# Deeper gathers and a re-ordered routing part in a gated long-convolution and expert kernel

## The chip, the core and the metric

The kernel runs on one core of a Trainium2 chip. The metric is the device time of one execution in microseconds (us). TensorE multiplies matrices, VectorE and ScalarE work on rows of 128 partitions, GpSimd does the same from SBUF and issues the indexed transfers, SyncE issues the plain ones. The rows call them PE, DVE, ACT, POOL and SP; PEld is TensorE's loading of the stationary operand.

## The reference

Two gated layers over x of shape (8, 128, 256). The first is a long convolution with 16 heads of 8 rows, the second a mixture of 32 experts over 1024 rows of 256 with a shared expert beside it.

```python
# layer 1, k = v = ctx, q = layernorm(x), 16 heads h of 8 rows, L = 256
kv  = einsum('bhil,bhjl->bijhl', k_, v_)
y   = irfft(rfft(kv, n=2L) * rfft(ssm_kernel, n=2L))[..., :L]
out = einsum('bijhl,bhil->bjhl', y + kv * D, q_)
x   = x + tanh(g_xattn) * out
# layer 2, inp = layernorm(x), T = 1024 rows, E = 32, K = 4, CAP = 128, F = 176, FS = 704
h   = w_norm * inp * rsqrt(mean(inp**2) + 1e-6)
w, sel = top_k(softmax(h @ w_router), 4)
# each expert takes its first 128 rows in order; slot = rank of the row among those that chose it
y_e = (silu(h_e @ w_gate[e]) * (h_e @ w_up[e])) @ w_down[e]
moe = sum over the 4 choices of w * y_e[slot]     # 0 where slot >= 128
sh  = sigmoid(h @ w_shared_gate) * ((silu(h @ sw_gate) * (h @ sw_up)) @ sw_down)
x   = x + tanh(g_ffn) * (inp + moe + sh)
```

## The kernel before

Each engine has one list of instructions, written out by hand, and waits on semaphores; nothing is planned at run time. The lists are the blocks `sp`, `pool`, `act`, `dve` and `pe` in `build`.

**Attention units.** The batch is cut into two halves of four (g = 0, 1), the heads into four chunks of four. A unit is one head of one half, 32 in all. The products of row pairs (`product`, L249, three per half and chunk) are made by VectorE for the first chunk and by GpSimd for the seven others. TensorE convolves them with the head's Toeplitz matrix (`unit`, L839 and L840) into a ring of four banks, after GpSimd has added the skip weight to the matrix's diagonal (`add_skip`, L276). VectorE multiplies by the query (`unit_mul`, L568 and L570) and sums over eight rows (`unit_sum`, L578); nine of the sums are on GpSimd instead (`sum_unit`). The queries are normalised by ScalarE (`normalise`, L391), transposed by TensorE (`prepare_T`, L823) and copied by ScalarE (`transposed_out`, L396).

**Routing.** When a half's 16 units are done, its rows go through `out_T`, `add_out`, `out_stats`, `out_ask`, `roots`, `norms`, `rows` (normed rows z), `rows_T` and `rows_T_out` to `logits` (L870). `choose` (L624 to L634) finds the four best experts and a 0/1 table `chosen`; `ranks` counts by matmuls who came first; `place` (L642 to L648) makes one-hots of the slots; `slot_rows` on TensorE turns them into a table of rows per expert, which `slot_rows` on VectorE writes as indices (L655). For the first half this runs among the units of the second half; for the second half after the last unit.

**Shared expert.** 704 hidden columns are six chunks per half. A chunk is a gate and an up product of six matmuls each (`sh_gu`, L915, each operand split in a high and a low part by `stage`, `stage_lo` and `low_part`), a silu (`sh_silu`, ScalarE), a product (`sh_mul`, VectorE) and four matmuls down (`sh_dn`, L928). The first half's six stand between the last unit and the experts, the second half's after the experts.

**Experts.** GpSimd gathers the rows of expert e into one of RX = 4 buffers (`gather`, L320), as soon as the transpose of expert e - 4 is done, and scatters results from one of RY = 4 (`scatter`, L325). In its list gather s + RX stands before scatter s - 2. TensorE, step by step: transposes of expert t + 1 (L979), gate/up of t (L991), down of t - 2 (L1012), transposes of t - 1 (L1003). Weights come in pairs of experts into seven slots, asked for by SyncE when an earlier pair is through.

## Time and profile before

| | |
|---|---|
| median of the runs shown | 249.23 us (248.54 to 255.82, 3 runs) |
| the profiled execution | 248.18 us, its span 246.0 us |
| TensorE | busy 197.6 us (80%), mean granted clock 0.924 of full |
| VectorE, GpSimd, ScalarE | busy 127.0, 123.6 and 79.8 us |
| DMA | 42.59 MB, 173 GB/s over the span |

Times in the trace run from the start of the span. A row of work gives start, duration and what was done; in brackets stands how long the engine was idle just before it and what ended that. A matmul row's duration is modelled and overlaps the next one's, so distances between starts are the safer measure. The granted clock is a share of 2.4 GHz: 1.00 over a stretch is the upper level throughout, 0.5 the lower (1.2 GHz).

### The profile page before, as it was taken

To read this page: it belongs to the slowest core of one execution; us is meant where nothing else is said; L and a number is where in the kernel's file an instruction comes from. 1 tells how busy PE (TensorE), PEld (TensorE's weight loads), DVE (VectorE), ACT (ScalarE), POOL (GpSimd) and SP (SyncE) were. 2 spreads that over 40 slices of the span, in tenths; PEclk is the share of its full clock that TensorE was granted. 3 is DMA by queue.
4 is the path that set the end of the run, shared out by engine and by line. 5 is a ranking of instruction groups with operands and counts; after the bars stand their busy time and mean duration, and the time that the engine had idled before them with its cause. 6 is when DMAs were issued, how large, how long until landed. Compare 5 with 4: busy or idle time off the path is not lost.

```text
span 246.0 us, 3011 instructions
## 1 busy us (share of the span) xinstructions
PE 197.6 (80%) x900; PEld 148.6 (60%) x900; DVE 127.0 (52%) x347; ACT 79.8 (32%) x187; POOL 123.6 (50%) x143
## 2 busy tenths in 40 slices
PE   0295888659708689999996969878888999899992
PEld 0172555437507477787774747666666777688871
DVE  2459999997995628521433221313131323135885
ACT  2934360035300371501343322424332444361100
POOL 3599699567448041420357373757574774410000
PEclk9999999967955957999998897999999999999997
DMA  6999993000059970110239495888883322139902
GB/s 143 360 391 344 334 385 141 4 1 0 1 171 306 287 264 24 31 57 0 64 104 308 135 296 188 236 282 239 275 246 103 107 89 70 52 120 354 312 15 85
DMA packets 21119, 42.59 MB, mean 173 GB/s; under 512 B 3062, under 2 KB 14267, under 8 KB 21104
## 3 DMA queue, kind: packets, MB, share of 16 engines
q1 hardware_dynamic: 17456, 34.05, 42.9%
q0 software_dynamic: 3072, 8.08, 10.4%
q10 hardware_dynamic: 576, 0.27, 0.5%
q8 instruction: 7, 0.11, 0.2%
q14 instruction: 8, 0.07, 0.1%
HBM read 32.22 MB, written 10.49 MB: 174 GB/s over the span
## 4 chain that ended last, share of the span: by engine, by line
PE 48%; DVE 18%; DMA 18%; POOL 6%; issue 6%; ACT 3%; SPq 0%; DVEq 0%; POOLq 0%
DMA toep<-z_scratch,row_of 15%; PE bank L915 12%; PE bank L991 9%; PE bank L928 8%; PE bank L1012 6%; DVE prod L568 3%; DMA toep<-in_L_xattn_ssm_kernel 3%; PE bank L839 3%; POOL kv L249 3%; DVE prod L570 3%; PE bank L979 2%; PE bank L870 2%; DVE oT L578 2%; POOL y_scratch L325 2%; DVE slot_hot L648 1%
## 5 line engine op out<-in xcount | busy, mean ns | idle before, releaser
L325 POOL DMA_INDIRECT y_scratch<-toep,row_to x32 | 32.6, 1018 | 31.0 <-ACT toep L462 23.7
L839 PE MATMUL bank<-kv,toep 128*128 128x384 f32 x64 | 29.5, 545 | 21.5 <-POOL toep L276 11.6
L320 POOL DMA_INDIRECT toep<-z_scratch,row_of x32 | 31.3, 977 | 25.3 <-PE bank L979 12.8
L709 DVE TENSOR_TENSOR act_u<-act_g,bank 128x176 f32<-128x176 f32 x32 | 10.8, 337 | 54.2 <-ACT act_g L456 54.2
L991 PE MATMUL bank<-wgu,xeT 128*128 128x352 f32 x80 | 28.2, 476 | 0.0
L915 PE MATMUL bank<-xs_hi,sgu_hi 128*128 128x512 f32 (+1 forms) x48 | 21.5, 448 | 7.1 <-DVE xs_lo L687 7.1
L839 PEld LDWEIGHTS bank<-kv,toep 128*128 128x128 f32 x64 | 10.6, 200 | 25.8 <-issue 24.5
L249 POOL TENSOR_TENSOR kv<-ctxT 128x512 f32<-128x512 f32 x21 | 25.4, 1233 | 0.1
L928 PE MATMUL bank<-sdn,sa 128*128 128x256 f32 (+1 forms) x96 | 24.7, 404 | 0.0
L568 DVE TENSOR_TENSOR prod<-bank,qT 128x128 f32<-128x128 f32 x64 | 19.7, 386 | 5.7 <-ACT qT L396 5.7
L696 DVE TENSOR_TENSOR sa<-kv,bank 128x512 f32<-128x512 f32 (+1 forms) x12 | 8.1, 685 | 27.0 <-PE bank L915 13.6
L1012 PE MATMUL bank<-wdn,toep 88*128 88x256 f32 x80 | 21.1, 386 | 1.0 <-DVE toep L715 1.0
L979 PE MATMUL bank<-ident,toep 128*128 128x128 f32 x64 | 13.9, 300 | 9.9 <-DMA toep<-z_scratch,row_of 9.9
L928 PEld LDWEIGHTS bank<-sdn,sa 128*128 128x128 f32 (+1 forms) x96 | 18.9, 201 | 3.5 <-issue 0.3
L715 DVE COPY toep<-bank 88x256 f32<-88x256 f32 x32 | 13.5, 421 | 13.8 <-PE bank L1003 13.8
L570 DVE TENSOR_TENSOR prod<-bank,qT 128x256 f32<-128x256 f32 x32 | 20.0, 626 | 0.0
L1012 PEld LDWEIGHTS bank<-wdn,toep 88*128 88x128 f32 x80 | 15.4, 195 | 6.7 <-DVE toep L715 1.5
L915 PE MATMUL bank<-xs_hi,sgu_lo 128*128 128x512 f32 (+1 forms) x48 | 19.5, 406 | 0.0
L915 PE MATMUL bank<-xs_lo,sgu_hi 128*128 128x512 f32 (+1 forms) x48 | 19.4, 405 | 0.0
L456 ACT ACTIVATE act_g<-bank 128x176 f32<-128x176 f32 x32 | 10.2, 318 | 27.4 <-PE bank L991 27.4
L840 PEld LDWEIGHTS bank<-kv,toep 128*128 128x128 f32 x64 | 13.0, 204 | 9.5 <-issue 1.8
L462 ACT ACTIVATE toep<-bank 128x256 f32<-128x256 f32 x32 | 12.3, 384 | 19.8 <-PE bank L1012 19.8
(112 smaller groups left out, 337.3 us busy)
## 6 DMA issues: line engine op xcount, KB each, us to landing
wgu<-in_w_gate_up SPq DMA_DIRECT2D x10, 704.0 KB
kv<-in_w_gate_up SPq DMA_DIRECT2D x6, 704.0 KB
y_scratch<-zeros SPq DMA_DIRECT2D x1, 4096.0 KB, 24.9
kv<-y_scratch SPq DMA_DIRECT2D x8, 512.0 KB, 7.6
wdn<-in_L_ffn_w_down SPq DMA_DIRECT2D x10, 352.0 KB
kv<-in_L_ffn_w_down SPq DMA_DIRECT2D x6, 352.0 KB
toep<-in_L_xattn_ssm_kernel SPq DMA_DIRECT2D x4, 512.0 KB, 9.2
z_scratch<-z SPq DMA_DIRECT2D x2, 512.0 KB, 7.4
```

Source lines behind the costliest of these rows:

```text
L249: eng.tensor_tensor(kv[:, (g * HC + hc) % KR, n * LO * LO:(n + 1) * LO * LO].rearrange("p (i j) n -> p i j n", i=LO), rows.unsqueeze(2).br ...
L320: nc.gpsimd.indirect_dma_start(xe[:, e % RX], None, z_dram, bass.IndirectOffsetOnAxis(ap=row_of[:, e:e + 1], axis=0)).then_inc(in_xe[e % R ...
L325: nc.gpsimd.indirect_dma_start(y_dram, bass.IndirectOffsetOnAxis(ap=row_to[:, e:e + 1], axis=0), ye[:, e % RY], None, bounds_check=TOPK * ...
L568: V.tensor_tensor(to[:, 0:LO, :, n * LO:(n + 1) * LO].rearrange("p j n i -> p j i n"), o[:, n * LO:(n + 1) * LO], q[:, n * LO:(n + 1) * LO ...
L570: V.tensor_tensor(to[:, LO:HD].rearrange("p j n i -> p j i n"), o[:, LO:].rearrange("p i j n -> p j i n"), q.unsqueeze(1).broadcast_to((P, ...
L715: V.tensor_copy(aT[:, e % 2].rearrange("p c t -> p (c t)"), bank[4 + e % 2][0:HALF, 0:2 * P]).then_inc(at_ready, 1)
L839: T.matmul(o, toep[:, h, 0:P], pairs, start=True, stop=False)
L915: last = T.matmul(to[v % 2][0:m], sgu[w][:, n, c, i * P:i * P + m], xs[a][:, c], start=(c == 0 and k == 0), stop=(c == 1 and k == 2))
L928: last = T.matmul(B_ACC[j // 2][:, (j % 2) * D:(j % 2 + 1) * D], sa[0:m, v % 2, j * P:(j + 1) * P], sdn[0:m, i], start=(i == 0 and j % 2 = ...
L979: last = T.transpose(bank[2 + e % 2][:, c * P:(c + 1) * P], xe[:, e % RX].rearrange("p (d c) -> p c d", c=2)[:, c], ident[:])
L991: last = T.matmul(bank[u][:, 0:2 * F].rearrange("p (n f) -> p n f", n=2), xeT[:, u, c], slot_gu(e // 2 % SLOTS)[:, u, :, c], start=(c == 0 ...
L1012: last = T.matmul(bank[7][:, 0:D], aT[:, e % 2, c], slot_dn(e // 2 % SLOTS)[:, e % 2, c], start=(c == 0), stop=(c == 1))
```

## The change

- Eight row buffers for gathers instead of four.
- The query part comes first at the start, is shared between ScalarE and VectorE (two of the first half's four normalisations and one of its two copies go to VectorE), and TensorE transposes before unit 0. The first Toeplitz chunk is loaded and completed in two parts. VectorE makes the products of two chunks of the first half instead of one.
- GpSimd sums eight units instead of nine. The counting of the first half's choices goes from VectorE to two GpSimd additions, the second half's to two VectorE additions.
- ScalarE copies the logits and the first half's ranks to SBUF; `choose` and `place(0)` read the copies. `ranks(0)` stands behind the last unit, `place(0)` behind the second half's norms.
- Shared chunk 0 stands in TensorE's list behind unit 29, chunk 1 directly behind the last unit and the ranks; their products stand on VectorE before and behind the last unit's work. The other chunks and the down products are spread among the second half's routing steps, two chunks cut into gate and up.

Semaphore declarations, the copy's buffer and some context are left out.

```diff
-    RX, RY = 4, 4
+    RX, RY = 8, 4
...
-on_pool = (8, 11, 14, 17, 20, 23, 25, 27, 29)
+on_pool = (8, 11, 14, 16, 19, 22, 25, 28)
...
 def _(sp):
...
-    sp.dma_start(toep[:, 0:QH], ker[:, 0:QH]).then_inc(in_toep[0], 16)
+    sp.dma_start(toep[:, 0:2], ker[:, 0:2]).then_inc(in_toep[0], 16)
+    sp.dma_start(toep[:, 2:QH], ker[:, 2:QH]).then_inc(in_toep[1], 16)
...
-        sp.dma_start(toep[:, n * QH:(n + 1) * QH], ker[:, n * QH:(n + 1) * QH]).then_inc(in_toep[n], 16)
+        sp.dma_start(toep[:, n * QH:(n + 1) * QH], ker[:, n * QH:(n + 1) * QH]).then_inc(in_toep[n + 1], 16)
...
+def halves(g):
...
+    return slot_hot[:, QB * g:QB * (g + 1)].rearrange("p b k s -> p (b k s)").bitcast(F32)[:, 0:QB * 2 * E].rearrange(
+        "p (b k e) -> p b k e", b=QB, k=2)
...
-    def add_skip(hc):
-        pool.wait_ge(in_toep[hc], 16)
-        pool.wait_ge(diag_ready, QH * (hc + 1))
-        heads = slice(QH * hc, QH * (hc + 1))
+    def add_skip(n):
+        pool.wait_ge(in_toep[n], 16)
+        heads = slice(2 * n, 2 * n + 2) if n < 2 else slice(QH * (n - 1), QH * n)
+        pool.wait_ge(diag_ready, heads.stop)
...
+    def count_choices(g):
...
+        bs = slice(QB * g, QB * (g + 1))
+        two = halves(g)
+        pool.wait_ge(onehot_ready, g + 1)
+        nc.gpsimd.tensor_tensor(two, onehot[:, :, 0:2], onehot[:, :, 2:4], ALU.add).then_inc(paired, 1)
+        pool.wait_ge(paired, 1)
+        with nc.allow_low_precision(reason="counts of at most one"):
+            nc.gpsimd.tensor_tensor(chosen[:, bs], two[:, :, 0], two[:, :, 1], ALU.add).then_inc(chosen_ready, 1)
...
     add_skip(0)
-    for hc in range(1, HC):
+    add_skip(1)
+    add_skip(2)
+    for hc in range(2, HC):
         pairs(0, hc, (0, 1, 2))
-        add_skip(hc)
-    pool.wait_ge(skip_added, HC)
+        add_skip(hc + 1)
+    pool.wait_ge(skip_added, HC + 1)
     pairs(1, 0, (0, 1, 2))
     sum_unit(8)
     pairs(1, 1, (0, 1))
...
     pairs(1, 2, (0,))
     sum_unit(14)
     pairs(1, 2, (1, 2))
-    sum_unit(17)
-    pairs(1, 3, (0, 1))
-    sum_unit(20)
-    pairs(1, 3, (2,))
+    sum_unit(16)
+    pairs(1, 3, (0, 1, 2))
+    sum_unit(19)
     low_part(0)
-    sum_unit(23)
     low_part(1)
+    sum_unit(22)
+    low_part(2)
+    low_part(3)
     sum_unit(25)
-    low_part(2)
-    sum_unit(27)
-    low_part(3)
-    sum_unit(29)
+    count_choices(0)
+    sum_unit(28)
     scale_rows(0)
     token_numbers(0)
     scale_rows(1)
...
     def normalise(g):
...
-        for b in range(QB * g, QB * (g + 1)):
+        for b in range(QB * g, QB * g + (GB if g == 0 else QB)):
...
     def transposed_out(g):
-        for lb in range(NB):
+        for lb in range(NB if g else 1):
...
+    def logits_out(g):
+        act.wait_ge(logits_done, g + 1)
+        A(arg[:, QB * g:QB * (g + 1), 0:NR], B_LOG[:, 0:QB * 64].rearrange("p (b n) -> p b n", b=QB)[:, :, 0:NR],
+          ACT.Copy).then_inc(log_copied, 1)
...
+    def ranks_out():
+        act.wait_ge(rank_done, 1)
+        A(rank_sb[:], B_RANK[:, 0:QB * 64].rearrange("p (b n) -> p b n", b=QB)[:, :, 0:E], ACT.Copy).then_inc(rank_copied, 1)
...
     act.wait_ge(in_skip, 16)
     diagonal(0)
     root(0)
+    normalise(0)
     diagonal(1)
-    normalise(0)
+    transposed_out(0)
     diagonal(2)
-    transposed_out(0)
     diagonal(3)
     root(1)
     act.wait_ge(in_gates, 32)
...
     rows_T_out(0, 0)
     rows_T_out(0, 1)
     stage(0)
+    logits_out(0)
     base(0)
     choice_numbers(0)
+    ranks_out()
+    sh_silu(0)
+    sh_silu(1)
+    A(primed[:, 1:2], primed[:, 0:1], ACT.Sqrt)
     roots(1)
     rows(1)
     rows_T_out(1, 0)
     rows_T_out(1, 1)
-    sh_silu(0)
-    sh_silu(1)
+    sh_silu(2)
+    logits_out(1)
+    sh_silu(3)
     choice_numbers(1)
+    act.wait_ge(log_copied, 2)
     A(half_tanh[:], arg[:, :, E], ACT.Tanh, scale=0.5).then_inc(half_ready, 1)
-    sh_silu(2)
     base(1)
-    sh_silu(3)
     sh_silu(4)
...
     def unit_mul(v):
...
-        if h == 0:
-            dve.wait_ge(t_out, NB * (g + 1))
+        if h == 0 and g:
+            dve.wait_ge(t_out, 1 + NB)
+        elif h == 0:
+            dve.wait_ge(t_out, 1)
+            dve.wait_ge(t_out_dve, 1)
...
     def choose(g):
-        dve.wait_ge(logits_done, g + 1)
-        if g:
-            dve.wait_ge(tok_hot_ready, g)
-            dve.wait_ge(k_hot_ready, TOPK * g)
...
-        log = B_LOG[:, 0:QB * 64].rearrange("p (b n) -> p b n", b=QB)
+        dve.wait_ge(log_copied, g + 1)
+        log = arg[:, qs]
...
-        step(V.tensor_copy(arg[:, qs, 0:NR], log[:, :, 0:NR]))
...
-        step(V.tensor_tensor(onehot[:], expert_no[:].unsqueeze(1).unsqueeze(1).broadcast_to((P, QB, TOPK, E)),
-                             topi[:, qs, 0:TOPK].unsqueeze(3).broadcast_to((P, QB, TOPK, E)), ALU.is_equal))
-        settle()
-        with nc.allow_low_precision(reason="counts of at most one"):
-            V.tensor_reduce(chosen[:, qs], onehot[:].rearrange("p b k e -> p b e k"), AX.X, ALU.add).then_inc(chosen_ready, 1)
+        if g:
+            dve.wait_ge(tok_hot_ready, 1)
+            dve.wait_ge(k_hot_ready, TOPK)
+        V.tensor_tensor(onehot[:], expert_no[:].unsqueeze(1).unsqueeze(1).broadcast_to((P, QB, TOPK, E)),
+                        topi[:, qs, 0:TOPK].unsqueeze(3).broadcast_to((P, QB, TOPK, E)), ALU.is_equal).then_inc(onehot_ready, 1)
+        if g:
+            two = halves(1)
+            dve.wait_ge(onehot_ready, 2)
+            step(V.tensor_tensor(two, onehot[:, :, 0:2], onehot[:, :, 2:4], ALU.add))
+            settle()
+            with nc.allow_low_precision(reason="counts of at most one"):
+                V.tensor_tensor(chosen[:, qs], two[:, :, 0], two[:, :, 1], ALU.add).then_inc(chosen_ready, 1)
...
     def place(g):
-        dve.wait_ge(rank_done, g + 1)
...
+        if g:
+            dve.wait_ge(rank_done, 2)
+            rank = B_RANK[:, 0:QB * 64].rearrange("p (b n) -> p b n", b=QB)
+        else:
+            dve.wait_ge(rank_copied, 1)
+            dve.wait_ge(chosen_ready, 1)
+            rank = rank_sb[:]
...
-        rank = B_RANK[:, 0:QB * 64].rearrange("p (b n) -> p b n", b=QB)
...
     def arguments():
+        dve.wait_ge(log_copied, 2)
...
     def sh_y(g):
-        dve.wait_ge(sdn_done, CH * (g + 1))
+        dve.wait_ge(acc_done, g + 1)
...
+            if j == 2:
+                dve.wait_ge(sdn_done, CH * (g + 1))
...
+    def normalise():
+        dve.wait_ge(rq_ready, 1)
+        for b in range(GB, QB):
+            V.tensor_scalar(q_sb[:, b], x_sb[:, b], rq[:, b:b + 1], nbq[:, b:b + 1], ALU.mult,
+                            ALU.add).then_inc(q_ready_dve, 1)
...
+    def transposed_out():
+        dve.wait_ge(t_in, 2)
+        V.tensor_copy(qT[:, 0, :, QB:2 * QB], PREP[1][:].rearrange("p (b n) -> p n b", b=QB)).then_inc(t_out_dve, 1)
...
     dve.wait_ge(in_ctx[0], 16)
     product(V, 0, 0, 0, kv0_ready)
     q_scales(0)
+    normalise()
     product(V, 0, 0, 1, kv0_ready)
     product(V, 0, 0, 2, kv0_ready)
-    dve.wait_ge(consts, 6)
+    transposed_out()
+    dve.wait_ge(in_ctx[1], 16)
+    product(V, 0, 1, 0, kv0_ready)
+    product(V, 0, 1, 1, kv0_ready)
     for v in range(LAST):
         g, n = divmod(v, UNITS)
         unit_mul(v)
         if v:
             unit_sum(v - 1)
         if g == 0:
-            if n == 1:
+            if n == 0:
+                product(V, 0, 1, 2, kv0_ready)
+            if n == 3:
                 q_stats(2)
-            if n == 2:
+            if n == 4:
                 q_ask(1)
-            if n == 3:
+            if n == 5:
                 q_scales(1)
             if n == 6:
                 dve.wait_ge(tanh_ready, 1)
...
                 out_ask(0)
             if n == 5:
                 norms(0)
+            if n == 9:
+                stage_lo(0)
             if n == 10:
                 choose(0)
-            if n == 12:
-                place(0)
-            if n == 13:
-                stage_lo(0)
+            if n == 14:
+                sh_mul(0)
     unit_sum(LAST - 1)
...
+    sh_mul(1)
     add_out(2)
     out_stats(2)
     add_out(3)
     out_stats(3)
     out_ask(1)
     norms(1)
-    sh_mul(0)
-    sh_mul(1)
+    place(0)
+    sh_mul(2)
     choose(1)
+    sh_mul(3)
     place(1)
     slot_rows()
-    sh_mul(2)
     arguments()
-    sh_mul(3)
     shared_gate()
     sh_mul(4)
...
     def prepare_T(g):
-        pe.wait_ge(q_ready, QB * (g + 1))
+        if g:
+            pe.wait_ge(q_ready, GB + QB)
+        else:
+            pe.wait_ge(q_ready, GB)
+            pe.wait_ge(q_ready_dve, GB)
...
     def unit(v):
...
-        if g == 0:
-            pe.wait_ge(skip_added, hc + 1)
-            pe.wait_ge(kv_ready, 3 * hc) if hc else pe.wait_ge(kv0_ready, 3)
+        if v < 2:
+            pe.wait_ge(skip_added, 1)
+        elif g == 0:
+            pe.wait_ge(skip_added, hc + 2)
+        if g == 0 and hc < 2:
+            pe.wait_ge(kv0_ready, 3 * (hc + 1))
...
-            pe.wait_ge(kv_ready, 3 * (HC + hc))
+            pe.wait_ge(kv_ready, 3 * (g * HC + hc - 1))
...
-            pe.wait_ge(t_out, NB * Q)
+            pe.wait_ge(t_out, 1 + NB)
...
-            pe.wait_ge(chosen_ready, 1)
+            pe.wait_ge(log_copied, 1)
...
-            pe.wait_ge(slot_hot_ready, 1)
+            pe.wait_ge(rank_copied, 1)
...
     def slot_rows(g):
+        pe.wait_ge(log_copied, 2)
...
-    def sh_gu(v):
+    def sh_gu(v, parts=(0, 1)):
...
-            pe.wait_ge(t_out, NB * Q)
+            pe.wait_ge(t_out, 1 + NB)
...
-        for n, to, done in ((0, B_GATE, gate_done), (1, B_UP, up_done)):
+        for n in parts:
+            to, done = ((B_GATE, gate_done), (B_UP, up_done))[n]
...
+            if i == CH - 1 and j == 1:
+                last.then_inc(acc_done, 1)
...
-    unit(0)
...
-    for v in range(1, LAST):
+    for v in range(LAST):
...
-        if v == 10:
+        if v == 11:
...
                 rows_T(1)
             if n == 11:
                 logits(0)
-            if n == 14:
-                ranks(0)
...
-    sh_gu(0)
+            if n == 13:
+                sh_gu(0)
...
+    ranks(0)
+    sh_gu(1)
     out_T(2)
     out_T(3)
-    sh_gu(1)
+    sh_gu(2)
+    sh_gu(3)
     rows_T(2)
     rows_T(3)
+    sh_dn(0)
     logits(1)
-    sh_dn(0)
+    sh_dn(1)
+    sh_gu(4, (0,))
     ranks(1)
+    sh_gu(4, (1,))
+    sh_dn(2)
     slot_rows(0)
-    sh_gu(2)
+    sh_gu(5, (0,))
     slot_rows(1)
-    sh_dn(1)
-    sh_gu(3)
-    sh_dn(2)
-    sh_gu(4)
+    sh_gu(5, (1,))
...
-    sh_gu(5)
```

## Rows read from the trace of the kernel before

**Rows 1.** Busy time by stretch: start:end, length, then each engine's time; PEclk, DMA, GB/s
```profile
15.14:77.46 62.32, 43.92 (x179) 29.40 (x178) 60.14 (x167) 17.48 (x34) 46.73 (x56) 0.87 0.53 175
77.46:118.34 40.88, 37.22 (x209) 29.81 (x208) 16.65 (x51) 12.08 (x26) 10.12 (x12) 0.86 0.38 119
118.34:214.28 95.94, 85.01 (x383) 64.28 (x382) 26.74 (x69) 34.74 (x95) 57.59 (x58) 0.96 0.57 178
```

**Rows 2.** Timeline of TensorE, expert loop: start, duration, line, operation
```profile
121.39 1.35 PE L991 MATMUL bank<-wgu,xeT 128*128 128x352 f32 x4
...
133.80 2.55 PE L991 MATMUL bank<-wgu,xeT 128*128 128x352 f32 x4
...
198.55 1.35 PE L991 MATMUL bank<-kv,xeT 128*128 128x352 f32 x4
...
206.07 1.35 PE L991 MATMUL bank<-wgu,xeT 128*128 128x352 f32 x4
```

**Rows 3.** Who waited for whom: us in total, times, longest us
```profile
PE bank L979 <- DMA toep<-z_scratch,row_of: 9.9, 5, 2.1
```

**Rows 4.** The gathers' line, L320
```profile
DMA to landing us min/median/max: 2.7/6.4/7.4
```

**Rows 5.** Timeline of GpSimd, expert loop
```profile
197.26 1.02 POOL L325 DMA_INDIRECT y_scratch<-toep,row_to  x1 [0.30 <-issue]
...
198.59 0.98 POOL L320 DMA_INDIRECT toep<-z_scratch,row_of  x1 [0.30 <-issue]
```

**Rows 6.** The scatters' line, L325
```profile
DMA to landing us min/median/max: 2.3/2.7/6.4
```

**Rows 7.** Busy time by stretch, experts while weights are loaded
```profile
126.00:186.00 60.00, 50.10 (x221) 37.63 (x220) 15.20 (x38) 20.77 (x56) 38.08 (x38) 0.94 0.78 242
```

**Rows 8.** Timeline of the start
```profile
8.14 1.28 DVE L249 TENSOR_TENSOR kv<-ctxT 128x512 f32<-128x512 f32 x2
...
8.89 2.06 ACT L391 ACTIVATE q_sb<-x_sb,nbq,rq 128x256 f32<-128x256 f32 x4
...
12.70 1.67 PE L823 MATMUL bank<-ident,q_sb 128*128 128x128 f32 x8
...
15.14 0.63 DVE L568 TENSOR_TENSOR prod<-bank,qT 128x128 f32<-128x128 f32 x2 [5.72 <-ACT qT L396]
```

**Rows 9.** Timeline, unit 25 on TensorE and a function table load on ScalarE
```profile
52.91 1.62 PE L839 MATMUL bank<-kv,toep 128*128 128x384 f32 x2 [2.65 <-DVE prod L570]
...
88.50 1.28 ACT L444 ACT_TABLE_LOAD   x1
```

**Rows 10.** Timeline of VectorE: variances and choice of both halves
```profile
50.59 1.19 DVE L599 TENSOR_SCALAR rv_in<-mv 128x4 f32<-128x4 f32 x1
...
61.74 0.49 DVE L624 MAX8 top<-bank 128x8 f32<-128x32 f32 x4 [1.47 <-PE bank L870]
...
63.98 1.05 DVE L634 TENSOR_REDUCE chosen<-onehot 128x128 bf16<-128x512 f32 x1
...
83.48 0.16 DVE L599 TENSOR_SCALAR rv_in<-mv 128x4 f32<-128x4 f32 x1
```

**Rows 11.** Busy time by stretch, from the start to the end of place(0)
```profile
67.36:71.46 4.10, 0.02 (x1) 0.00 (x0) 4.03 (x6) 0.00 (x0) 1.93 (x2) 0.65 0.29 82
```

**Rows 12.** Chain of waits: start, us, engine, line, number
```profile
17.18 0.49 DVE oT L578
...
74.46 5.04 PE bank L915 x12
79.50 0.45 PE bank L853 x4
...
88.54 3.62 PE bank L870 x16
...
105.25 1.73 PE bank L928 x8
106.98 2.73 PE bank L915 x12
```

More of the change, by code:

```diff
@@ L82, in build @@
         hot = sb("hot", [P, B, TOPK, 2, E], F16)
+        rank_sb = sb("rank_sb", [P, QB, E])
         row_of = sb("row_of", [P, E], I32)
@@ L142, in build @@
         in_x = [sem(f"in_x{i}") for i in range(3)]
-        in_toep = [sem(f"in_toep{i}") for i in range(HC)]
+        in_toep = [sem(f"in_toep{i}") for i in range(HC + 1)]
         in_w = [sem(f"in_w{i}") for i in range(SLOTS)]
@@ L150, in build @@
             "pool_step consts tanh_ready wr_ready split_hi split_lo")
-        dve_step, ve_ready, sd_ready, rq_ready, q_ready, t_in, t_out, diag_ready, skip_added = sems(
-            "dve_step ve_ready sd_ready rq_ready q_ready t_in t_out diag_ready skip_added")
+        dve_step, ve_ready, sd_ready, rq_ready, q_ready, q_ready_dve, t_in, t_out, t_out_dve, diag_ready, skip_added = sems(
+            "dve_step ve_ready sd_ready rq_ready q_ready q_ready_dve t_in t_out t_out_dve diag_ready skip_added")
         kv_ready, kv0_ready, unit_done, unit_read, oT_ready, oT_shared, halved, oT_out, x1_ready = sems(
@@ L162, in build @@
             "xs_hi_ready xs_ready gate_done up_done ssilu_done sa_ready sdn_done sy_read")
-        added = sem("added")
+        added, acc_done, log_copied, rank_copied, onehot_ready, paired = sems(
+            "added acc_done log_copied rank_copied onehot_ready paired")
         B_OUT = B_XT = (bank[7], bank[3])
```

## The prediction

> **What bounds the kernel now.** I read the stages first (busy time by stretch), then in each stage the chain of waits, then the timeline of the engine that the chain names. Three stretches matter [rows 1]: the attention units from the first unit product on VectorE (15.14) to the last unit sum (77.46), the routing and shared part from there to the first gate/up product of expert 0 (118.34), and the 32 experts up to 214.28. In the first VectorE is busy 60.1 of 62.3 us: it sets the pace. In the second TensorE is busy 37.2 of 40.9 us, at a mean granted clock of 0.86. In the third TensorE is idle for 10.9 of 95.9 us.
>
> The experts first. In steady running gate/up products follow each other at (206.07 - 198.55) / 3 = 2.507 us. Expert 2's starts at 121.39 and expert 30's at 206.07: 28 steps in 84.68 us where 28 x 2.507 = 70.2, so **14.5 us are lost** [rows 2]. Five waits of the row transposes for a gather, 9.9 us together, are most of it [rows 3]; after some of them the clock is at its lower level and four products take 2.55 instead of 1.35 us [rows 2]. A gather lands 2.7 to 7.4 us after its issue, the median is 6.4 [rows 4], and with four row buffers it is issued behind the scatter of three experts earlier, about three steps (7.5 us) before it is needed. The scatter ahead of it on GpSimd takes 1.02 and 0.30 us of issue, the gather itself 0.98 [rows 5]: the lead is all used up.
>
> **Part 1, eight gathers ahead.** The gather of expert e now waits for the transpose of e-8, so it is issued seven steps (17.5 us) ahead; less 1.3 us for the scatter before it and 7.4 us for the slowest landing, over 8 us stay spare. The 14.5 us go. What is late next: GpSimd's own pair of issues, 0.98 + 0.30 + 1.02 + 0.30 = 2.60 us [rows 5] a step against TensorE's 2.507, which drifts 0.09 us a step, at most 2.2 us over the 24 steps that still gather; the four result buffers allow a scatter 10.0 us from ready to landed and it needs 1.3 + 6.4 (the slowest landing [rows 6]) + 2.2 = 9.9 at the very worst, and usually far less, as the drift is only whole when the weights are through. The transfers: a step moves half of a weight pair (704 + 352 KB by the shapes), one gather and one scatter of 128 KB, 803 kB in 2.507 us = 320 GB/s; the stretch with weights ran 242 GB/s at a busy share of 0.78 [rows 7], so some 310 at full share. Weights so slip by about 3% over 18 steps (1.5 us), and are asked for 11 steps before use: free. The four additional gathers in front cost 4 x 1.28 us of GpSimd while TensorE still has shared chunks: free. **-14.5.**
>
> **Part 2, the start ("queries first").** VectorE sits idle for 5.72 us before the first unit product, for the query copy [rows 8]. The chain in it: four normalisations on ScalarE (2.06), unit 0 on TensorE, eight transposes (1.67), two copies. Now ScalarE does two normalisations, straight after the scales (8.2 + 1.0 = 9.3), the transposes come before unit 0 (11.1), each engine copies one half (11.8), then VectorE makes two products of chunk 1 (0.64 each, from the 1.28 for two [rows 8]): 13.1, while unit 0, at the lower clock like unit 25 (1.62 and about 0.64 [rows 9]), ends near 13.4. Bounds: 13.1, and 15.14 if it gains nothing. I take 14.0, because of the next point: -1.1. The split of the first kernel chunk in two moves one DMA issue on SP (about 0.4 us) ahead of the others; they land long before use.
>
> **Part 3, chunk 1's products on VectorE.** One of the three lies within the units (+0.64). Both sources are in SBUF, with GpSimd working on SBUF beside it. The trace shows what that can do: a 4-element operation that takes 0.16 us by itself took 1.19 while GpSimd ran a product [rows 10]. Bounds for the third product: 0 and one GpSimd product (1.2) of waiting; I take 0.4, so +1.0, and 0.6 went into the start above. The Trainium skill ("SBUF — State Buffer", Who interferes with whom) says that a VectorE instruction with two SBUF inputs and a GpSimd one that reads SBUF exclude each other for a whole instruction, which speaks against this step; taken to its end (each of three products behind a whole GpSimd one) it would add an estimated 2.6 us, giving 222.7. [...]
>
> **Part 4, VectorE's load in the units.** The first half's placing (one-hots by rank) leaves: 4.10 us [rows 11]. Its counting reduce goes to GpSimd: 1.05 us [rows 10]. The wait of 1.47 us for the logits [rows 10] goes too, but the low-part operation now stands at unit 25 and waits for the same transposes and copies one unit (1.5 us) earlier: I put a wait of equal length there, net 0, bounds -1.5 and +1.5. One unit sum more on VectorE: +0.49 [rows 12]. The first shared product (512 elements, like the 0.64 above): +0.64.
>
> New is a **wait in front of that product**, with the last unit's product and two sums queued behind it. It needs ScalarE's silu, which stands behind ScalarE's copy of the ranks, which wait for TensorE behind the last unit. From unit 29: unit 29 (1.2 at full clock), a shared chunk (2.73 [rows 12]), units 30 and 31 (2.4, half of what the lower clock takes), ranks (0.7), copy and silu (0.9) and the function table load between them (1.28 [rows 9]) = 9.2 us. VectorE has 7.6 us to do in the same time: the choice without the reduce (2.1) and the units 26 to 30 that it trails by, 5.5. So it waits 1.6; at the lower clock (5.04 for the chunk [rows 12], 2.3 a unit) some 6. TensorE has little idle time from unit 25 on, so I take 1.6; bounds 0 and 6. Sum of the attention: -1.1 + 1.0 - 4.1 - 1.05 + 0 + 0.49 + 0.64 + 1.6 = **-2.5.**
>
> **Part 5, routing and shared part.** Now TensorE's list is dense, chunks and down products filling the stretches in which it waited for the norms, the choice and the placing. Its work from the last sum to expert 0, at full clock: four chunks of 2.73 = 10.9, six down products of 1.73 = 10.4, logits 1.8 (half of the 3.62 at the lower clock), 16 transposes at 0.45 per four = 1.8 [rows 12], ranks and row sums 1.7 and expert 0's transposes 0.65 (estimates), 0.6 of waiting for the normed rows and 0.5 of hand-overs: 28.4. I add 1.5 for running at the lower clock after the 2 us in which it waits for the last sum (the 1.2 us of [rows 2] and a little): 29.9 against 40.88 [rows 1], **-11.0.** The gain is 4.8 us of two chunks (one now inside the units, one beside their last 2 us and the wait above), some 3 us of idle time and 3 us of lower clock. What must stay hidden: the choice (3.2) lies beside a down product and half a chunk, placing (3.8) beside a chunk half, a down product and the first row sums, and the first half's placing beside two chunks. The first gather is issued with 5.0 us of TensorE work still ahead of the first transposes, and needs 1.2 + 2.8.
>
> The tail after the experts is untouched (31.7 us); the earlier release of two of its last four additions is behind other VectorE work: 0. **Sum:** 248.18 (the profiled execution; its span is 246.0) - 14.5 - 2.5 - 11.0 = **220.2 us**. That execution lies 1.05 us under the median of the runs shown, 249.23.
>
> **Rivals.**
> *Transfers take the gathers' place as the limit* (0.12): at 320 GB/s asked and 310 seen, gathers queue behind weights and half of the stalls return. For it: all five stalls lie in the stretch with weights. Against: a lead of 17.5 us. 220.2 + 7 = 227.
> *The interlacing does not pack* (0.17): the wait before the shared product is 6 us (+4.4), and idle time and low clock stay as they are (+3 +1.7): 229. For it: clock 0.86 [rows 1] and a chunk at 5.04. Against: more continuous work on TensorE than before.
> *The lock at every product* (0.08): three waits of 1.2 us where 1.0 us in all is taken [rows 10], 222.7, inside the range. Against: the two products of VectorE before took 0.64 us each [rows 8].
> *All covers hold* (0.13): no lock, no wait at the low part or at the shared product, no clock loss: -1.0 - 1.5 - 1.6 - 1.5 - 0.6 = 214.
> *Slower* (0.03): scatters share one queue with up to eight gathers in flight. If a scatter lands over 8.7 us after its issue, ScalarE waits for a result buffer in every step and the pace is a quarter of ready-to-landed. With 12.3 us to land it is (1.3 + 12.3) / 4 = 3.4 us, and 32 steps cost 28.6 us more: 249; above that the kernel is slower. The longest landing so far was 6.4 [rows 6].
> *The deeper ring does nothing* (0.02): the stall is the transfer itself; 234.7.
>
> **Numbers.** Forecast 0.45, at 220; its own range is 216 to 225. The range 213 to 231 takes in the better case, the two that give back part, and the bounds of the start, the locks and the waits. Faster by over 2% (below 244.2; about what a measurement here can tell from no change): 0.94, all cases but the slower one and a mixture of the bad ones; within 2%: 0.03; slower: 0.03.
>
> **What would show it.** Part 1: no idle time of TensorE before the row transposes and steps of 2.51 us throughout; wrong if scatter landings or a wait for result buffers appear. Part 4: the last unit sum at 75 us; a wait of VectorE for the silu of chunk 0, 1 to 2 us long. Part 5: expert 0 some 30 us after the last unit sum, clock at 1.00 from the second chunk on. Wrong if TensorE shows gaps over 1 us there, or a chunk of 5 us.

## The result and the profile after

The changed kernel takes 217.9 us (median of four runs, 217.49 to 219.79) where the kernel before took 248.88 on the same chip (four runs, 245.75 to 255.82): **ratio 0.8807, 95% interval 0.8704 to 0.891**. The forecast was 220.0 (213 to 231). All ratios, and the medians of the experiments below, leave out runs that lay more than 1.5% above the fastest of their kernel. The profiled execution is one of 217.74 us with a span of 215.7, 30.3 less than before.

Busy time by stretch, the same three stages as [rows 1] (start:end, length, then PE, PEld, DVE, ACT, POOL, PEclk, DMA, GB/s), and a stretch of the experts while weights are loaded, as [rows 7]:

```profile
15.99:74.51 58.52, 47.03 (x192) 31.84 (x191) 55.86 (x166) 20.86 (x37) 45.70 (x53) 0.91 0.66 208
74.51:102.78 28.27, 28.05 (x191) 23.09 (x192) 20.47 (x57) 10.98 (x25) 10.76 (x11) 1.00 0.37 117
102.78:184.31 81.53, 80.50 (x383) 62.07 (x382) 25.96 (x67) 34.30 (x95) 57.64 (x58) 1.00 0.64 210
...
108.00:156.00 48.00, 48.00 (x233) 37.37 (x232) 15.58 (x40) 21.40 (x59) 37.03 (x37) 1.00 0.89 292
```

The stages are 3.8, 12.6 and 14.4 us shorter; the start is 0.85 us later, and the stretch after 184.31 is 0.3 shorter. In routing TensorE is busy 28.05 of 28.27 us and in the experts 80.50 of 81.53, both at clock 1.00, where the clock was 0.86 and 0.96 [rows 1]. TensorE shows no idle time in the 48 us of the last row.

TensorE in the expert loop, to be held against [rows 2]; here the row transposes (L1054) show no wait in brackets:

```profile
113.13 0.40 PE L1054 MATMUL bank<-ident,toep 128*128 128x128 f32 x2
113.36 1.35 PE L1066 MATMUL bank<-wgu,xeT 128*128 128x352 f32 x4
...
115.64 0.40 PE L1054 MATMUL bank<-ident,toep 128*128 128x128 f32 x2
115.87 1.35 PE L1066 MATMUL bank<-wgu,xeT 128*128 128x352 f32 x4
```

The gathers' line (L338, as [rows 4]):

```profile
DMA to landing us min/median/max: 2.7/4.7/6.8
```

The scatters' line (L343, as [rows 6]):

```profile
DMA to landing us min/median/max: 2.3/4.6/6.7
```

And from who waited for whom (us in total, times, longest):

```profile
ACT toep L490 <- DMA y_scratch<-toep,row_to: 4.3, 4, 1.4
```

The five waits of [rows 3] are gone. A new one has appeared on ScalarE, four times for a result buffer; TensorE shows no idle time beside it. By the median the gathers land sooner than before (4.7 us against 6.4 [rows 4]) and the scatters later (4.6 against 2.7 [rows 6]).

VectorE between the last units, with the two waits that the forecast named (in brackets), the product of shared chunk 0 (L741) and the first half's placing, now behind the norms:

```profile
61.62 1.28 DVE L732 TENSOR_TENSOR xs_lo<-xnT,xs_hi 128x1024 fp32r<-128x1024 f32 x1 [1.45 <-ACT xs_hi L445]
...
71.72 0.69 DVE L741 TENSOR_TENSOR sa<-kv,bank 128x512 f32<-128x512 f32 x1 [0.48 <-ACT kv L472]
...
79.93 0.69 DVE L686 TENSOR_TENSOR slot_hot<-onehot,rank_sb 128x512 f32<-128x512 f32 x1
80.65 0.69 DVE L688 TENSOR_REDUCE pos<-slot_hot 128x16 f32<-128x512 f32 x1
81.37 2.89 DVE L692 TENSOR_TENSOR slot_hot<-slot_no,pos 128x1024 f16<-128x1024 f32 x2
```

TensorE in the routing part: transposes of the last unit's rows, chunks, then the normed rows (L931), a down product (L1000) and the logits (L940), with a wait of 0.16 where the kernel with the old order has over 5 (e11 below):

```profile
74.57 1.09 PE L923 MATMUL bank<-ident,oT 128*128 128x128 f32 x8 [1.76 <-DVE oT L614]
75.42 0.48 PE L987 MATMUL bank<-xs_hi,sgu_hi 128*128 128x512 f32 x1
...
81.77 0.74 PE L931 MATMUL bank<-ident,z 128*128 128x128 f32 x4 [0.16 <-ACT z L425]
82.35 1.89 PE L1000 MATMUL bank<-sdn,sa 128*128 128x256 f32 x8
84.08 1.87 PE L940 MATMUL bank<-wr,xnT 128*128 128x33 f32 x16
```

### The profile page after: what moved, and what is told of

Same layout as the page of the kernel before. It is cut to its first block, busy times and chain, and to the rows that moved or that the text cites. A ratio compares the mean times of both kernels' runs of the same rounds, so it can differ in the third digit from the quotient of the medians.

```text
span 215.7 us, 3022 instructions
## 1 busy us (share of the span) xinstructions
PE 188.1 (87%) x900; PEld 143.0 (66%) x900; DVE 130.9 (61%) x352; ACT 81.2 (38%) x190; POOL 123.3 (57%) x140
## 3 DMA queue, kind: packets, MB, share of 16 engines
q0 software_dynamic: 3072, 8.08, 11.8%
## 4 chain that ended last, share of the span: by engine, by line
PE 70%; DVE 9%; POOL 9%; ACT 4%; issue 4%; DMA 3%; ACTq 0%; DVEq 0%; POOLq 0%
PE bank L1066 18%; PE bank L1087 13%; PE bank L987 11%; PE bank L1000 8%; POOL kv L257 7%; PE bank L909 6%; PE bank L1054 4%; PE bank L1078 3%; DMA skip_sb<-in_L_xattn_D 3%; PE bank L910 3%; POOL toep L284 2%; PE bank L940 2%; DVE x_sb L858 1%; DVE stats L626 1%; DVE prod L604 1%
## 5 line engine op out<-in xcount | busy, mean ns | idle before, releaser
L343 POOL DMA_INDIRECT y_scratch<-toep,row_to x32 | 32.3, 1009 | 16.9 <-ACT toep L490 10.4
L338 POOL DMA_INDIRECT toep<-z_scratch,row_of x32 | 31.9, 997 | 15.3 <-issue 7.9
L909 PE MATMUL bank<-kv,toep 128*128 128x384 f32 x64 | 30.9, 568 | 9.2 <-DVE prod L606 7.8
L1066 PE MATMUL bank<-wgu,xeT 128*128 128x352 f32 x80 | 27.0, 460 | 0.0
L1000 PE MATMUL bank<-sdn,sa 128*128 128x256 f32 (+1 forms) x96 | 22.7, 381 | 0.0
L257 POOL TENSOR_TENSOR kv<-ctxT 128x512 f32<-128x512 f32 x18 | 22.6, 1284 | 0.1
L762 DVE COPY toep<-bank 88x256 f32<-88x256 f32 x32 | 13.5, 421 | 13.4 <-PE bank L1078 13.4
L987 PE MATMUL bank<-xs_hi,sgu_hi 128*128 128x512 f32 (+1 forms) x48 | 20.4, 424 | 0.3 <-DVE prod L606 0.3
L909 PEld LDWEIGHTS bank<-kv,toep 128*128 128x128 f32 x64 | 11.7, 216 | 13.5 <-issue 10.2
L490 ACT ACTIVATE toep<-bank 128x256 f32<-128x256 f32 x32 | 12.3, 384 | 21.5 <-PE bank L1087 17.2
L910 PEld LDWEIGHTS bank<-kv,toep 128*128 128x128 f32 x64 | 13.6, 213 | 10.2 <-issue 3.0
L1000 PEld LDWEIGHTS bank<-sdn,sa 128*128 128x128 f32 (+1 forms) x96 | 17.8, 189 | 3.1 <-issue 0.3
L987 PE MATMUL bank<-xs_hi,sgu_lo 128*128 128x512 f32 (+1 forms) x48 | 18.8, 391 | 0.0
L910 PE MATMUL bank<-kv,toep 128*128 128x192 f32 x64 | 17.4, 357 | 0.0
L1066 PEld LDWEIGHTS bank<-wgu,xeT 128*128 128x128 f32 x80 | 13.8, 193 | 4.2
```

Source lines behind the costliest of these rows:

```text
L257: eng.tensor_tensor(kv[:, (g * HC + hc) % KR, n * LO * LO:(n + 1) * LO * LO].rearrange("p (i j) n -> p i j n", i=LO), rows.unsqueeze(2).br ...
L338: nc.gpsimd.indirect_dma_start(xe[:, e % RX], None, z_dram, bass.IndirectOffsetOnAxis(ap=row_of[:, e:e + 1], axis=0)).then_inc(in_xe[e % R ...
L343: nc.gpsimd.indirect_dma_start(y_dram, bass.IndirectOffsetOnAxis(ap=row_to[:, e:e + 1], axis=0), ye[:, e % RY], None, bounds_check=TOPK * ...
L762: V.tensor_copy(aT[:, e % 2].rearrange("p c t -> p (c t)"), bank[4 + e % 2][0:HALF, 0:2 * P]).then_inc(at_ready, 1)
L909: T.matmul(o, toep[:, h, 0:P], pairs, start=True, stop=False)
L910: T.matmul(o[:, :, QB:NC], toep[:, h, P:2 * P], pairs[:, :, 0:QB], start=False, stop=True).then_inc(unit_done, 1)
```

## The experiments

Two theories stood against each other: that the gain is the sum of separate pieces, each worth what its stage says, and that the pieces depend on each other or on something else that the change does. Ratios are to the kernel before on the same chip. The table reads three marks from each profiled execution: the first unit product on VectorE, the first `add_out` (where the first half's units have come through), the last unit sum; then the stage lengths in us. Routing runs from the last unit sum to the first gate/up product; the experts' stage is counted here to the start of the first shared chunk behind them, which makes it 0.35 us shorter than in the rows above.

| kernel | first product | add_out(0) | last sum | routing | experts |
|---|---|---|---|---|---|
| before | 15.14 | 44.36 | 77.46 | 40.88 | 95.59 |
| changed | 15.99 | 45.80 | 74.51 | 28.27 | 81.18 |
| e1, four buffers | 14.78 | 44.98 | 73.24 | 28.27 | 94.63 |
| e2, only eight buffers | 15.52 | 44.49 | 77.03 | 40.34 | 81.16 |
| e3, old start | 15.29 | 45.36 | 74.27 | 28.25 | 82.15 |
| e7, placing within the units | 15.97 | 45.74 | 79.85 | 28.26 | 81.41 |
| e11, old routing order | 16.09 | 45.90 | 74.61 | 39.23 | 81.16 |
| e12, low part later | 15.96 | 45.75 | 72.38 | 28.61 | 81.46 |
| e13, changed, once more | 15.92 | 45.72 | 75.39 | 29.39 | 81.46 |
| e14, e12 with the old start | 15.03 | 44.37 | 71.08 | 28.61 | 81.39 |
| e15, e12 once more | 14.81 | 45.02 | 71.69 | 28.61 | 81.96 |

**The ring undone (e1) and the ring alone (e2).** e1 is the changed kernel with

```diff
-    RX, RY = 8, 4
+    RX, RY = 4, 4
```

> The changed kernel with four row buffers instead of eight, all else as changed. Theory (the lead of a gather is too short with four): the 14.4 us between the two kernels' expert loops come back, 217.9 + 14.4 = 232.3 us, with idle time of TensorE before the row transposes. Rival (the re-ordered routing part, which hands the experts over earlier and with the clock up, is what removed the stalls): the loop stays at 81.5 us and the time at 218 to 220.

e2 is the kernel before with `RX, RY = 8, 4`.

> The kernel before with eight row buffers, nothing else changed. Theory: the loop goes from 95.9 to 81.5 us, all else stays: 248.9 - 14.4 = 234.5 us. Rival (transfers are the limit when the weights come in without pauses): half of it, 241 to 242 us.

Measured: e1 231.13 us, ratio 0.9322 (0.9243 to 0.9401); e2 233.1, ratio 0.9466 (0.935 to 0.9581). The product of the two, 0.882, is within the interval of the whole change's ratio, 0.8807. The ring and the rest add up, and the ring is worth 13.5 us (e1 against changed) to 14.4 (e2 against before) by the experts' stage. In e1 the stalls are back, six now. Who waited for whom in e1:

```profile
PE bank L1054 <- DMA toep<-z_scratch,row_of: 10.4, 6, 2.7
```

Two of them in TensorE's timeline of e1:

```profile
116.62 0.50 PE L1054 MATMUL bank<-ident,toep 128*128 128x128 f32 x2 [2.09 <-DMA toep<-z_scratch,row_of]
...
129.59 0.51 PE L1054 MATMUL bank<-ident,toep 128*128 128x128 f32 x2 [2.67 <-DMA toep<-z_scratch,row_of]
```

**Five buffers (e5).**

```diff
-    RX, RY = 8, 4
+    RX, RY = 5, 4
```

> The changed kernel with five row buffers. Theory (a gather is late when its lead is shorter than scatter issue plus landing): one buffer more than before is one step, 2.5 us, of lead more, about what each stall lasted, so nearly all stalls go: a loop of 81.5 to 83 us, 218 to 219.5 us. Rival (gathers queue behind the weights, and depth must cover a whole weight pair): half of the 14 us remain, 224 to 225 us.

Measured: 219.07 us, ratio 0.8816 (0.8756 to 0.8877), the whole gain. No transpose waits for a gather, though the longest landing is as long as before, 7.4 us [rows 4]. The gathers' line of e5:

```profile
DMA to landing us min/median/max: 2.7/4.6/7.4
```

One buffer more makes the lead of a gather's issue four steps, 10.0 us, against the 1.3 of the scatter ahead and 7.4 of landing: 8.7. With four buffers the lead was 7.5. The other three buffers bring nothing that shows.

**The old routing order (e11).** Chunks 0 and 1 stay early; TensorE's list behind them is as before, with ScalarE's and VectorE's lists to match (several calls on a line here):

```diff
 ranks(0); sh_gu(1); out_T(2); out_T(3)
-sh_gu(2); sh_gu(3); rows_T(2); rows_T(3); sh_dn(0); logits(1); sh_dn(1); sh_gu(4, (0,)); ranks(1)
-sh_gu(4, (1,)); sh_dn(2); slot_rows(0); sh_gu(5, (0,)); slot_rows(1); sh_gu(5, (1,)); sh_dn(3); sh_dn(4)
+rows_T(2); rows_T(3); logits(1); sh_dn(0); ranks(1); slot_rows(0); sh_gu(2); slot_rows(1)
+sh_dn(1); sh_gu(3); sh_dn(2); sh_gu(4); ...
```

> The changed kernel with the second half's routing steps in a row, as in the order of before: chunks 2 to 5 and the down products stand behind the logits, with down product 0 beside the choice, chunk 2 beside the placing. Chunks 0 and 1 stay where the change put them. Theory (the chunks fill the waits of TensorE's list for norms, choice and placing): about 6 us of idle time before the normed rows, 1.5 and 0.5 beside choice and placing, and 1 to 3 us of lower clock come back, 227 us. Rival (TensorE's work is the same in any order): 218 us.

Measured: 228.39 us, ratio 0.9181 (0.9099 to 0.9263). Routing takes 39.23 us, 10.96 more than in the changed kernel and only 1.65 less than before. The routing stretch of e11, by busy time:

```profile
74.61:113.84 39.23, 33.12 (x190) 26.98 (x191) 20.46 (x57) 12.66 (x26) 13.91 (x14) 0.78 0.32 99
```

And TensorE's timeline in it:

```profile
80.88 2.11 PE L931 MATMUL bank<-ident,z 128*128 128x128 f32 x8 [5.12 <-ACT z L425]
83.92 3.63 PE L940 MATMUL bank<-wr,xnT 128*128 128x33 f32 x16 [0.93 <-ACT xnT L438]
87.36 3.76 PE L1000 MATMUL bank<-sdn,sa 128*128 128x256 f32 x8
```

Taking two chunks (5.5 us of work at the upper clock) out of the stage saved hardly anything, because one of them, chunk 1, had covered about half of the wait for the normed rows. In the kernel before, TensorE waits 2.38 us for these rows behind that chunk:

```profile
85.50 2.11 PE L861 MATMUL bank<-ident,z 128*128 128x128 f32 x8 [2.38 <-ACT z L406]
```

With the chunk gone TensorE waits 5.12 us. The other chunk, chunk 0, took 5.04 us at the lower clock and ended at 79.50 [rows 12], 2.0 us behind the last unit sum; that is about what was saved. In e11 and in the kernel before alike, logits and down product behind the wait then run at the lower clock (logits 3.63 and 3.62 [rows 12], for 1.87 in the changed kernel). So the 10.96 us that the interlacing brings are 5.9 us of idle time (6.11 in e11 against 0.22) and 5.1 us of the same work done at the upper clock (33.12 against 28.05 us busy).

**Placing back in the units (e7).** `ranks(0)` behind unit 28 and `place(0)` in VectorE's unit 29; both leave their new places.

```diff
+                    if n == 13:
+                        place(0)
...
-            place(0)
...
+                    if n == 12:
+                        ranks(0)
...
-            ranks(0)
```

> The changed kernel with the first half's ranks and placing back among the second half's units (ranks behind unit 28, placing on VectorE behind unit 29). Theory (VectorE sets the pace of the units, and behind the norms the placing is covered by two shared chunks on TensorE): the last unit sum 3.3 us later (3.8 for the placing, less the 0.5 us wait for chunk 0's silu), the routing stage unchanged, 221 us. Rival (the units are paced by other things, the placing filled idle time): 218 us.

Measured: 223.74 us, ratio 0.9009 (0.8945 to 0.9074); the attention stage is 5.4 us longer, where 3.3 was expected. The placing takes 5.5 us there (70.10 to 75.56), more than the 4.10 that it took before [rows 11]. VectorE and GpSimd in e7:

```profile
70.10 1.17 DVE L686 TENSOR_TENSOR slot_hot<-onehot,rank_sb 128x512 f32<-128x512 f32 x1
71.31 0.69 DVE L688 TENSOR_REDUCE pos<-slot_hot 128x16 f32<-128x512 f32 x1
72.03 3.61 DVE L692 TENSOR_TENSOR slot_hot<-slot_no,pos 128x1024 f16<-128x1024 f32 x2
...
69.29 3.28 POOL L333 TENSOR_TENSOR z<-z,wn_row 128x256 f32<-128x256 f32 x4
72.53 2.02 POOL L323 TENSOR_TENSOR hot<-onehot,tok_no 128x512 f16<-128x512 f32 x1
```

Beside GpSimd the first operation took 1.17 us where it took 0.69 with GpSimd idle (79.93 in the changed kernel), and the one-hots 3.61; the sum between them kept its 0.69. In the changed kernel the one-hots took 2.89, and there GpSimd's four rows beside them, issued 0.39 us later, took 4.47 instead of 3.28:

```profile
81.76 4.47 POOL L333 TENSOR_TENSOR z<-z,wn_row 128x256 f32<-128x256 f32 x4 [8.05 <-PE bank L931]
```

The Trainium skill ("SBUF — State Buffer", Who interferes with whom) says that a VectorE instruction with two SBUF inputs and a GpSimd one that reads SBUF shut each other out, that a `tensor_reduce` never does on this chip, and that the order of issue decides who waits. These rows agree on all three points: in e7 GpSimd's rows were under way when VectorE's operation of 70.10 came, and VectorE's got longer; in the changed kernel VectorE's one-hots came first, and GpSimd's rows got longer.

**Products of chunk 1 back on GpSimd (e4), the whole old start (e3).** e4 alters VectorE's and GpSimd's lists for chunk 1 alone; e3 also puts back four normalisations on ScalarE, unit 0 ahead of the transposes, and the Toeplitz chunk in one piece.

```diff
-            product(V, 0, 1, 0, kv0_ready)
-            product(V, 0, 1, 1, kv0_ready)
...
-                    if n == 0:
-                        product(V, 0, 1, 2, kv0_ready)
...
-            for hc in range(2, HC):
+            for hc in range(1, HC):
```

> The changed kernel with only chunk 1's products back on GpSimd; queries first and the split loads stay. Theory (the three products on VectorE, of which two took 3.07 us together beside GpSimd's work, are what makes the start late): first unit product near 13.9 us instead of 15.99, 216 to 217 us. Rival (GpSimd, with 3.6 us more to do, is then late for the units from 4 on): units 4 to 8 wait for its products, 217.9 us or more.

> The changed kernel with the start of before: unit 0 before the query transposes, all four normalisations and both copies on ScalarE, the first Toeplitz chunk in one piece, chunk 1's products on GpSimd. Theory from the two traces (VectorE's first unit product is at 15.99 after and 15.14 before, and three products more stand on VectorE): the start costs, so 216.5 to 217.2 us. Rival (the prediction's step: the start gains 1.1 us and the products cost 1.0): 217.9 us or more. A third: GpSimd, which has the products back, is late with the second half's and holds up units from 16 on: 219 us or more.

Measured: e4 217.49 us, ratio 0.8751 (0.868 to 0.8823); e3 218.95, ratio 0.8799 (0.8726 to 0.8873). Neither differs from the changed kernel. The profiled execution of e4 (219.99 us, above its median) doesn't show the start that e4's theory expected. The first unit product stands at 15.93 and not near 13.9: GpSimd's products begin at 9.97, and beside them VectorE's two products of chunk 0 took 3.37 us instead of 1.28 [rows 8].

**Chunk 0 behind the last unit (e10).** `sh_gu(0)` moves from behind unit 29 to behind the last unit and the ranks, its product behind the last unit sum.

```diff
-                    if n == 14:
-                        sh_mul(0)
...
+            sh_mul(0)
             sh_mul(1)
...
-                    if n == 13:
-                        sh_gu(0)
...
             ranks(0)
+            sh_gu(0)
             sh_gu(1)
```

> The changed kernel with shared chunk 0 behind the last unit, next to chunk 1, and its product behind the last unit sum. Theory from the trace after (TensorE idles 1.8 us before the last transposes and 0.3 before chunk 1, and trails VectorE by less than a chunk): the chunk fits there as well, the 0.5 us wait of VectorE goes, its product still costs 0.7 us on the way to the norms, which chunks 2 and 3 cover: 217.0 to 218.5 us. Rival (the prediction: two chunks of 2.73 us are gained by lying beside the units): one of them comes back less the 1.2 us of wait and product, 219.5 us.

Measured: 216.8 us, ratio 0.8722 (0.865 to 0.8793). The last sum is at 73.35 instead of 74.51, routing 28.65. The 219.5 us of the rival didn't come; e10 and the changed kernel are not apart by their ratios. The silu wait is gone; what VectorE still waits for within the units is the high part.

**That wait taken away too (e12), beside the changed kernel (e13).** e12 is e10 with the low part and the choice two units later, and with `sh_gu(0)` ahead of the ranks:

```diff
-                    if n == 9:
+                    if n == 11:
                         stage_lo(0)
-                    if n == 10:
+                    if n == 12:
                         choose(0)
...
+            sh_gu(0)
             ranks(0)
-            sh_gu(0)
```

> The changed kernel with chunk 0's shared product and silu behind the last unit, ahead of the first half's ranks, its product on VectorE behind the last unit sum, and the low part of the first half and its choice one unit later (units 11 and 12). Theory: what VectorE still waits for within attention in the changed kernel are ScalarE's high part (1.5 us, once) and the silu of chunk 0 (0.5 us); both go, the last unit sum comes near 72.5 instead of 74.5, routing stays at 28.3 to 28.7 and the time is 215 to 216.5 us. Rival: VectorE's idle there was cover for units that TensorE and GpSimd could not feed faster, so the waits only move behind later products, or the later choice makes the ranks and the placing late: the last sum at 73.5 to 75 and the time 216.8 to 218.5 us.

> The changed kernel once more, unaltered, to stand beside the previous one on the same chip. Both theories: 217.5 to 218.5 us; the first unit product somewhere in 14.8 to 16.1, which says how much of a difference in the start is variation.

Measured: e12 216.1 us (215.46 to 216.89, ratio 0.8746, 0.8699 to 0.8792), e13 218.06 (217.78 to 221.13, ratio 0.8839, 0.8774 to 0.8903). All six runs of e12 lie below all six of e13: **e12 beats the changed kernel by 2.0 us, 0.9%**. The intervals of the two ratios still overlap a little. The last sum stands at 72.38, where 72.5 was expected; that is 2.1 us earlier than in the first trace of the changed kernel and 3.0 earlier than in e13, and the two waits were 1.9 and 2.9 us together. What VectorE waited for from 14 to 80 us, of e12 and then of e13:

```profile
DVE prod L604 <- POOL oT L307: 0.5, 1, 0.5
DVE x_sb L620 <- PE bank L922: 0.4, 1, 0.4
DVE rv L642 <- ACT rv_sd L420: 0.3, 1, 0.3
```

```profile
DVE xs_lo L732 <- ACT xs_hi L445: 1.7, 1, 1.7
DVE sa L741 <- ACT kv L472: 1.3, 1, 1.3
DVE x_sb L620 <- PE bank L923: 1.0, 2, 0.6
```

The rival, that these waits only cover units which could not come faster, is out. TensorE then isn't idle ahead of the last transposes; in e13 it was, for longer than in the first trace:

```profile
75.44 1.97 PE L923 MATMUL bank<-ident,oT 128*128 128x128 f32 x8 [2.26 <-DVE oT L614]
```

After 2.26 us of idle time the eight transposes took 1.97 us, and after the 1.76 of the first trace 1.09. The granted clock from 76 to 78 us is 0.50 in e13 and 1.00 in the first trace, and routing is 1.1 us longer in e13 (29.39). The length of the gap alone doesn't decide it: in e7 the same transposes stand behind 2.29 us of idle time (79.90) and took 1.09, at clock 1.00.

**The start once more, with the waits gone (e14, e15).** e14 has e3's edit in e12, e15 is e12 unaltered.

> The kernel of e12 with the start of the kernel before (four normalisations on ScalarE, unit 0 ahead of the transposes, all products of chunk 1 on GpSimd). Without VectorE's waits for chunk 0's silu and for the high part, what the start costs or brings reaches the end. Theory of the prediction: the start with chunk 1's products brings nothing in sum (1.1 us gained, 1.0 lost), so 216 to 216.6 us. Rival A, that the two engines wait for each other in the start so that the change loses there: 214.5 to 215.5 us. Rival B, that the new start does gain: 216.8 to 217.5 us.

> The kernel of e12 once more, unaltered, on the same chip as the previous one: 215.5 to 216.5 us by both theories.

Measured: e14 215.55 us (215.22 to 219.05, ratio 0.8661, 0.8611 to 0.8711), e15 216.05 (215.81 to 217.34, ratio 0.868, 0.8641 to 0.8718). The new start with chunk 1's products brings nothing and costs nothing that the times show. They lean to the old start by 0.5 us, and so do the traces (last sum at 71.08 in e14, 71.69 in e15, 72.38 in e12): a small loss isn't excluded. VectorE and GpSimd at the start of the changed kernel, to be held against [rows 8]:

```profile
13.00 3.07 DVE L257 TENSOR_TENSOR kv<-ctxT 128x512 f32<-128x512 f32 x2
15.99 0.61 DVE L604 TENSOR_TENSOR prod<-bank,qT 128x128 f32<-128x128 f32 x2
16.45 0.63 DVE L606 TENSOR_TENSOR prod<-bank,qT 128x256 f32<-128x256 f32 x1
16.92 0.77 DVE L257 TENSOR_TENSOR kv<-ctxT 128x512 f32<-128x512 f32 x1
...
12.63 4.51 POOL L257 TENSOR_TENSOR kv<-ctxT 128x512 f32<-128x512 f32 x3
...
32.21 0.73 POOL L303 TENSOR_TENSOR prod<-prod 128x256 f32<-128x256 f32 x1 [4.90 <-DVE prod L606]
```

And GpSimd in e14, where VectorE has no product beside it:

```profile
10.51 3.61 POOL L256 TENSOR_TENSOR kv<-ctxT 128x512 f32<-128x512 f32 x3
```

In the kernel before, GpSimd began only as VectorE's two products of [rows 8] came to their end:

```profile
9.13 1.42 POOL L276 TENSOR_TENSOR toep<-toep,kv 128x512 f32<-128x512 f32 x1 [6.64 <-DMA toep<-in_L_xattn_ssm_kernel]
```

VectorE's two products take 3.07 us where two take 1.28 [rows 8], and GpSimd's three 4.51 where three take 3.61. The two engines together need 4.5 us for five products that one after the other need 4.9: they nearly take turns. And the time that GpSimd is spared ends as idle time ahead of its first sum (4.90 us), which waits for VectorE's unit 8; in the kernel before that wait is 2.16. From there GpSimd's own list sets the pace up to `add_out(0)` (13.5 us without a wait, 13.4 before), and a later unit 8 makes that later: 44.98 to 45.90 in the seven traces of the table with the new start, 44.36 to 44.49 in three of the four with the old one and 45.36 in the fourth.

Why the same start gives a first unit product at 14.8 in two traces and at 15.8 to 16.1 in seven is told by who of the two engines begins first. In e1, one of the two early ones:

```profile
8.18 0.16 DVE L585 SCALAR_TENSOR_TENSOR nbq<-mv,rq 128x4 f32<-128x4 f32 x1
...
12.18 2.68 DVE L257 TENSOR_TENSOR kv<-ctxT 128x512 f32<-128x512 f32 x2
...
12.65 4.97 POOL L257 TENSOR_TENSOR kv<-ctxT 128x512 f32<-128x512 f32 x3
```

In both early traces VectorE's pair begins 0.5 us ahead of GpSimd's products and takes 2.7 us. In the seven others it begins 0.08 to 0.37 us behind them, as above (13.00 and 12.63), and takes 3.1 to 3.3. VectorE comes to its pair 0.5 to 0.8 us later there; the query operations ahead of it took longer beside GpSimd's addition to the Toeplitz matrix (0.44 us in the changed kernel for the operation of 8.18). This order is read from the traces; no run varies it.

## Why the prediction was right, step by step

- **Part 1, eight gathers (-14.5).** Right: 14.4 by the stage, steps of 2.51 us, no wait for a gather, and the mechanism stands by e1, e2 and e5. Eight is more than is needed.
- **Part 2, the start (-1.1), and part 3, chunk 1 (+1.0).** Their sum, about nothing, can't be told from what was measured (e14 against e15); the terms were wrong. The first unit product stands at 14.8 to 16.1 over the traces, not at 14.0. The query copy ahead of the two products ended at 12.3 to 13.1, for 11.8. The third product, for which 0.4 of waiting was taken, waited 0.13 (0.77 for 0.64); the two that were put at 0.64 each took 1.8 more together, where 0.6 was allowed. The step that failed is "then VectorE makes two products of chunk 1 (0.64 each ...)": that row (8.14 to 9.42) was taken while GpSimd did nothing until 9.13. The 1.19 us of [rows 10], which the prediction read as a sign of what two sources in SBUF do, belong to an operation with one source.
- **Part 4, attention (-2.5).** By the last unit sum -2.95 (77.46 to 74.51; 75 was forecast). From `add_out(0)` on it is -4.39 (33.10 to 28.71 us), where the terms of that stretch summed to -2.4, and the start ate 1.4 of it. That the sum came so near is luck in part: what the start lost, later terms made up by coming out better than forecast. The placing was worth more than its 4.10, about 5.4 (e7). The wait for the high part, 1.45, was put rightly: it took the place of the 1.47 of [rows 10]. The wait for the silu was 0.48 in one trace and 1.29 in the other, where 1.6 was taken. Both waits were on the path: without them the last sum comes 2.1 to 3.0 us earlier and the kernel is 2.0 us faster (e12 against e13).
- **Part 5, routing (-11.0).** -12.6: the 28.4 us of TensorE's work and short waits were right to 0.2; the 1.5 for the lower clock failed to come in the first trace and came as 1.1 in e13. What was **wrong is the account of the gain**: "4.8 us of two chunks, some 3 of idle time, 3 of lower clock". With the old order behind them the two chunks bring 1.65 (e11). The other 10.96 are the interlacing, which fills the waits, 5.9 us, and keeps the clock at its upper level, 5.1 us.
- **Tail (0).** -0.3.

Of the rivals, *transfers* fell: 292 GB/s at a share of 0.89 without one stall where [rows 7] had 242 at 0.78; by that a full share is an estimated 328, above the 320 asked, and not 310. *Interlacing does not pack* fell on the 28.05 of 28.27 us. *The lock* was real, in the start and not at every product. *All covers hold* (214) wasn't reached by the change; e12 comes near it by removing two of the waits. *Slower* fell: the longest scatter landed after 6.7 us, below the 8.7 at which it was to decide, and the four short waits for a result buffer (4.3 us) stayed on ScalarE. *The deeper ring does nothing* fell with the 14.4 us.

## What to carry over

When independent work is moved away, ask first which wait it covered: two chunks moved alone were worth 1.65 us, and with the other chunks and down products spread over the waits 12.6. The ring needed a lead of one transfer's longest landing plus the issue ahead of it, 8.7 us here, and one buffer more gave that. Products moved from GpSimd to VectorE gained nothing that the times show: the two ran nearly in turns, and the time that GpSimd was spared became a wait.

## What was not expected of the hardware

- VectorE and GpSimd products with both sources in SBUF run almost in turns, and either can be the one that waits (from 1.28 us alone to between 2.68 and 3.34 for two on VectorE, from 3.61 alone to between 4.50 and 4.97 for three on GpSimd).
- At 292 GB/s over the stretch with weights no gather or scatter of the changed kernel landed later than 6.8 us after its issue, where in the kernel before, at 242 GB/s, the longest were 7.4 and 6.4 [rows 4, 6].
- TensorE went on at its upper clock behind an idle time of 1.76 us and at the lower one behind 2.26 us in the same place of the same kernel; in e7 it went on at the upper one behind 2.29 us.
